# Cross-attention and FFN block: probabilities normalised before their transposes, values on four column tiles, FFN output streamed

## The chip, the cores and the metric

The kernel runs on one core of a Trainium2 chip. The metric is the device time of one execution in microseconds (us); the time of a kernel is the median of its runs. The core's engines are TensorE (PE in the rows; its weight loads are PEld), VectorE (DVE), ScalarE (ACT), GpSimd (POOL) and SyncE (SP), which only issues transfers here. Each engine runs its own list of instructions in order; they meet at semaphores.

## The reference

`x` is 4 x 1024 rows of 256 numbers in fp32. Two layers are added to it:

```python
q = (layernorm(x) @ Wq + bq)            # 16 heads of 16
k = ctx @ Wk + bk; v = ctx @ Wv + bv    # 77 keys, one head shared by all 16
p = softmax(q k^T / 4)                  # per row and head, over 77 keys
x = x + (p v) @ Wo + bo
x = x + relu(layernorm(x) @ W1 + b1) @ W2 + b2   # 256 -> 1024 -> 256
```

## The kernel before

The 4096 rows are cut into eight blocks of 512, each of four tiles of 128 rows. Block 0 and block 1 are written out, blocks 2 to 6 are one hardware loop, block 7 is written out. In the step of block i the attention of block i runs together with the FFN of block i-1. All weights and most activations are kept as two fp32r parts, a high and a low one, and a product takes three passes (high-high, low-high, high-low).

The order is written out by hand on each engine. A step has two stretches.

Eight **units**: unit k is the scores of one tile of rows for eight heads (128 x 616 numbers, 8 heads of 77 keys). TensorE makes an FFN-in chunk (`ffn_in`, 6 matmuls of 512 columns, L332), transposes the unit's scores (5, L371) and makes the scores of unit k+2 (4 matmuls of 308 columns, L315). VectorE takes the maximum of each head and subtracts it (L761, L765) into one of two buffers `s_sub`. ScalarE exponentiates the transposed scores into `pT` (L588) and makes the two outputs of the Relu (L578, L582); of two of the eight chunks GpSimd makes the high part. GpSimd makes the low part of the hidden rows (L935) and adds `b2` to the residual (L939).

Then the **rest**: the values (`values_product`, L381) multiply `pT` by a matrix whose 64 columns are the values of two heads, 32 columns, and masks that add up the probabilities, 32 columns: these are the softmax's denominators. Two such products lie side by side on two 64-column tiles of TensorE. ScalarE turns a denominator into its inverse by a logarithm and an exponential (L595, L600) and VectorE multiplies (L773). Then come FFN-out of tiles 0 and 1 (24 matmuls of 256 columns each, L284), the output projection (24), the next block's queries (12, L306), FFN-out of tile 2, the transposes of the second norm's rows (L292), the first scores of the next block, FFN-out of tile 3 and the second scores. Between the transposes and the products that use them ScalarE makes the high and VectorE the low part (L567, L731). A norm is on VectorE three small operations on 128 x 4 numbers (L715, L718, L721), then four scalings of 256 columns (L725).

PSUM's eight banks: `s_ps` (4: scores, values, queries), `t_ps` (2: transposes, projection), `g_ps` (2: FFN).

Of the kernel before, what the change touches and what calls it, by code (L numbers as in the profile page):

```python
# [55 lines left out]
POOL_HIDDEN = (2, 5)  # L56

STAT_UNITS = (1, 1, 2, 2)
X2B_UNITS = (0, 1, 2, 3)
# [4 lines left out]
UNIT_PIECES = 5  # L64
# [6 lines left out]
def xattn_ffn(nc, x, ctx, Wq, bq, Wk, bk, Wv, bv, Wo, bo, W1, b1, W2, b2, out):  # L71
# [14 lines left out]
    with stack:  # L86
# [13 lines left out]
        zero_sb = sb("zero_sb", [P, 1])  # L100
# [14 lines left out]
        s_sub = sb("s_sub", [P, 2, PW])  # L115
# [5 lines left out]
        smax = sb("smax", [P, 2, HH])  # L121

# [43 lines left out]
        kv_bias_loaded, bias_loaded, ffn_bias_loaded = sem("kv_bias_loaded"), sem("bias_loaded"), sem("ffn_bias_loaded")  # L166
        wq_loaded, wo_loaded = sem("wq_loaded"), sem("wo_loaded")
        w1_loaded, w2_loaded = sem("w1_loaded"), sem("w2_loaded")
        x_loaded, out_stored = sem("x_loaded"), sem("out_stored")
# [21 lines left out]
        h_hi_pool = sem("h_hi_pool")  # L191
# [10 lines left out]

        ROWS_AFTER = 2

        SPLIT_K = 3
# [12 lines left out]
        def block_out(tp, first=False, more=True):  # L218

            if first:  # L220
                return (g_ps, s_ps[:, 0:2, :])[tp][:, :, 0:D]
            if more:
                return t_ps[:, tp, :].rearrange("p (t d) -> p t d", d=D)
            return (t_ps, s_ps[:, 2:4, :])[tp][:, :, 0:D]

        def values_out(g, first=False):

            return g_ps[:, g, :] if first and g < 2 else s_ps[:, 3 - g, :]

        def query_bank(m):  # L230
            return 3 - m
# [3 lines left out]
        def _(eng):  # L235
# [7 lines left out]
            eng.dma_start(bq_sb[:, :], bq.rearrange("(g p) -> p g", p=GD), allow_slow_non_contiguous=True).then_inc(bias_loaded, 16)  # L243
# [11 lines left out]
            def store(i, tp):  # L255
                eng.wait_ge(out_done, 2 * i + tp + 1)
                eng.dma_start(out_blk[i][:, 2 * tp:2 * tp + 2, :],
                              x2b[:, 2 * tp:2 * tp + 2, :]).then_inc(out_stored, 16)
# [11 lines left out]
            for t in range(NT):  # L270
                eng.wait_ge(out_done, 2 * (NBLK - 1) + t + 1)
                eng.dma_start(out_blk[NBLK - 1][:, t, :], x2b[:, t, :]).then_inc(out_stored, 16)
            eng.wait_ge(out_stored, 32 * (NBLK - 1) + 16 * NT)
# [3 lines left out]
        def _(eng):  # L277
# [10 lines left out]
            def transpose_rows(src, src_done, done, i):  # L288
                for t in range(NT):
                    eng.wait_ge(src_done, 4 * i + t + 1)  # L290
                    for c in range(KC):
                        tr = nc.tensor.transpose(t_ps[:, c, t * P:(t + 1) * P],  # L292
# [4 lines left out]
            def queries(first=False, parts=range(KC)):  # L297
                for m in parts:
                    for b in (HI, LO):
                        for c in range(KC):  # L300
                            if first and m == 0:
                                eng.wait_ge((xnT_hi, xnT_lo)[b], c + 1)
                            for a in ((HI, LO) if b == HI else (HI,)):
                                if first and m == 0 and a == LO and c == 0:
                                    eng.wait_ge(w_lo, 1)
                                last = nc.tensor.matmul(s_ps[:, query_bank(m), :], wq[:, a, c, m * P:(m + 1) * P],  # L306
# [4 lines left out]
            def scores(u):  # L311
                hf, t = divmod(u, NT)
                for j in range(2):
                    for a in (HI, LO):
                        last = nc.tensor.matmul(s_ps[:, 2 * (u % 2) + j, 0:GROW],  # L315
# [5 lines left out]
            def ffn_in(i, k, ffn_before=True):  # L321

                if k < 2 and ffn_before:
                    eng.wait_ge(out_done, 2 * i - 1 + k)
# [11 lines left out]
            def ffn_out(t, out=None, waits=None):  # L336

                def hidden_rows(a, k):
                    if waits is not None and a == HI:
                        eng.wait_ge(h_lo, waits + k + 1)  # L340
                    return hT[:, a, k, t * P:(t + 1) * P]

                if out is None:
                    out = g_ps[:, t // 2, (t % 2) * D:(t % 2 + 1) * D]
                mm3(out, hidden_rows,
# [707 lines left out]
```

## Time and profile before

| | |
|---|---|
| median of 3 runs | 404.33 us (404.27 to 408.69) |
| profiled execution, its own time | 405.58 us |
| its span | 403.9 us |
| mean granted TensorE clock in it | 0.995 |
| span of blocks 2 to 6, each | 46 us |

The span is what the profile covers; the execution's own time is 1.7 us more. In the rows a group is "line engine operation out<-in, shapes, count | busy us, mean ns of one | idle time ahead and what ended it". Matmuls overlap, so that their mean is longer than the distance from one to the next; the chain of waits shows the distances.

### The profile page before, as it was taken

To read this page: it belongs to the slowest core of one execution; us is meant where nothing else is said; L and a number is where in the kernel's file an instruction comes from. 1 tells how busy PE (TensorE), PEld (TensorE's weight loads), DVE (VectorE), ACT (ScalarE), POOL (GpSimd) and SP (SyncE) were. 2 spreads that over 40 slices of the span, in tenths; PEclk is the share of its full clock that TensorE was granted. 3 is DMA by queue.
4 is the path that set the end of the run, shared out by engine and by line. 5 is a ranking of instruction groups with operands and counts; after the bars stand their busy time and mean duration, and the time that the engine had idled before them with its cause. 6 is when DMAs were issued, how large, how long until landed. Compare 5 with 4: busy or idle time off the path is not lost.

```text
span 403.9 us, 7033 instructions
## 1 busy us (share of the span) xinstructions
PE 389.5 (96%) x2508; PEld 316.1 (78%) x2508; DVE 292.1 (72%) x567; ACT 233.4 (58%) x399; POOL 160.6 (40%) x170
## 2 busy tenths in 40 slices
PE   8889699998999999999999999999999999999997
PEld 7755578857985898859985898849986799849887
DVE  4896978578875898578974898568974988636541
ACT  4578356583368545793368644693368743692460
POOL 3470529420385124830285223840286213830210
PEclk9999989999999999999999999999999999999999
DMA  4900010000200002000200002000200000000101
GB/s 123 298 7 1 2 52 0 2 2 26 80 0 2 26 5 75 0 0 26 78 0 0 0 26 78 0 0 26 78 0 0 0 26 26 0 2 2 52 2 52
DMA packets 13303, 11.85 MB, mean 29 GB/s; under 512 B 2739, under 2 KB 13031, under 8 KB 13287
## 3 DMA queue, kind: packets, MB, share of 16 engines
q1 hardware_dynamic: 12743, 11.60, 9.2%
q8 instruction: 10, 0.16, 0.2%
q10 hardware_dynamic: 544, 0.03, 0.1%
q14 instruction: 6, 0.05, 0.0%
HBM read 7.44 MB, written 4.19 MB: 29 GB/s over the span
## 4 chain that ended last, share of the span: by engine, by line
PE 81%; DVE 8%; ACT 6%; SPq 2%; DMA 1%; issue 1%; DVEq 0%; ACTq 0%
PE g_ps L332 21%; PE g_ps L284 16%; PE s_ps L381 9%; PE t_ps L371 8%; PE s_ps L315 8%; PE s_ps L306 5%; PE t_ps L284 5%; PE t_ps L292 3%; PE s_ps L284 3%; ACT rden L595 3%; DVE att L773 2%; DVE s_sub L765 1%; ACT rden L600 1%; DMA bo_bc<-in_L_xattn_bo_dram 1%; DVE smax L761 1%; DVE attT L744 1%
## 5 line engine op out<-in xcount | busy, mean ns | idle before, releaser
L332 PE MATMUL g_ps<-x2nT,w 128*128 128x512 f32 x384 | 98.6, 394 | 0.2 <-ACT h_f L582 0.2
L935 POOL TENSOR_TENSOR hT<-h_f,hT 128x512 fp32r<-128x512 f32 x56 | 72.1, 1287 | 56.8 <-ACT h_f L582 55.7
L588 ACT ACTIVATE pT<-t_ps 128x640 f32<-128x640 f32 x62 | 43.8, 706 | 63.3 <-PE t_ps L371 62.9
L332 PEld LDWEIGHTS g_ps<-x2nT,w 128*128 128x128 f32 x384 | 68.7, 188 | 13.1 <-ACT h_f L582 2.0
L284 PEld LDWEIGHTS g_ps<-w,hT 128*128 128x128 f32 x624 | 73.1, 188 | 5.4 <-issue 4.9
L284 PE MATMUL g_ps<-w,hT 128*128 128x256 f32 x624 | 75.2, 278 | 0.0
L761 DVE TENSOR_REDUCE smax<-s_ps 128x8 f32<-128x616 f32 x64 | 50.8, 794 | 22.5 <-PE s_ps L315 21.9
L765 DVE TENSOR_TENSOR s_sub<-s_ps,smax 128x616 f32<-128x616 f32 x64 | 51.2, 800 | 5.6
L381 PE MATMUL s_ps<-pT,v_cur 128*64 128x512 f32 x240 | 54.5, 598 | 0.0
L907 POOL TENSOR_TENSOR xb<-x_sb,bo_bc 128x1024 f32<-128x1024 f32 x8 | 19.1, 2383 | 86.2 <-DVE xn L725 86.2
L315 PE MATMUL s_ps<-k_cur,qT 128*128 128x308 f32 x256 | 51.1, 321 | 1.0 <-DVE qT L738 1.0
L773 DVE TENSOR_TENSOR att<-s_ps,rden 32x512 f32<-32x512 f32 x60 | 41.0, 684 | 12.4 <-ACT rden L600 11.2
L371 PE MATMUL t_ps<-ident,s_sub 128*128 128x128 f32 x310 | 44.3, 273 | 0.9 <-DVE s_sub L765 0.9
L371 PEld LDWEIGHTS t_ps<-ident,s_sub 128*128 128x128 f32 x310 | 37.0, 140 | 10.2 <-DVE s_sub L765 3.2
L582 ACT ACTIVATE h_f<-g_ps,b_sb 128x512 f32<-128x512 f32 x64 | 44.0, 687 | 1.2 <-PE g_ps L332 1.2
L572 ACT ACTIVATE qT<-s_ps,bq_sb 64x512 fp32r<-64x512 f32 x32 | 21.9, 684 | 34.0 <-PE s_ps L306 32.2
L578 ACT ACTIVATE hT<-g_ps,b_sb 128x512 fp32r<-128x512 f32 x50 | 34.2, 684 | 8.4 <-PE g_ps L332 7.9
L381 PEld LDWEIGHTS s_ps<-pT,v_cur 128*64 128x64 f32 x240 | 16.0, 136 | 29.1 <-issue 28.7
L315 PEld LDWEIGHTS s_ps<-k_cur,qT 128*128 128x128 f32 x256 | 37.5, 189 | 1.6 <-DVE qT L738 1.4
L595 ACT ACTIVATE rden<-s_ps 32x512 f32<-32x512 f32 x60 | 35.3, 589 | 2.2 <-PE s_ps L381 0.8
L939 POOL TENSOR_TENSOR x2b<-x,b_bc 128x256 f32<-128x256 f32 x32 | 24.8, 779 | 23.0 <-DMA out_dram<-x2b 23.0
L306 PE MATMUL s_ps<-xnT,wq 128*128 128x512 f32 x96 | 25.1, 410 | 2.3 <-DVE xnT L731 2.3
(97 smaller groups left out, 444.9 us busy)
## 6 DMA issues: line engine op xcount, KB each, us to landing
x_sb<-in_x_dram SPq DMA_DIRECT2D x7, 512.0 KB, 3.6
out_dram<-x2b SPq DMA_DIRECT2D x14, 256.0 KB, 2.1
w_raw<-in_L_ffn_W_dram SPq DMA_DIRECT2D x2, 1024.0 KB, 8.3
x_sb<-in_x_dram SPq DMA_DIRECT2D x2, 256.0 KB, 3.2
out_dram<-x2b SPq DMA_DIRECT2D x4, 128.0 KB, 1.7
ctx_sb<-in_ctx_dram SPq DMA_DIRECT2D x1, 308.0 KB
wq_raw<-in_L_xattn_Wq_dram SPq DMA_DIRECT2D x1, 256.0 KB, 4.6
wo_raw<-in_L_xattn_Wo_dram SPq DMA_DIRECT2D x1, 256.0 KB, 5.0
```

Of the source, the lines that this page charges most:

```text
L284: last = nc.tensor.matmul(o, lhs(a, s), rhs(b, s), start=(j == 0), stop=(j == n - 1))
L306: last = nc.tensor.matmul(s_ps[:, query_bank(m), :], wq[:, a, c, m * P:(m + 1) * P], xnT[:, b, c, :], start=(a == b == c == 0), stop=(b == ...
L315: last = nc.tensor.matmul(s_ps[:, 2 * (u % 2) + j, 0:GROW], qT[:, 2 * hf + j, t * P:(t + 1) * P], k_cur[:, a, :, :].rearrange("p h k -> p ...
L332: last = nc.tensor.matmul(g_ps[:, k % 2, :], w1[:, a, c, k * P:(k + 1) * P], x2nT[:, b, c, :], start=(a == b == c == 0), stop=(b == LO and ...
L371: last = nc.tensor.transpose(subT(first, k)[:, c * P:(c + 1) * P], s_sub[:, k % 2, c * P:(c + 1) * P], ident[:, :])
L381: last = nc.tensor.matmul(values_out(g, first)[pair * VM:(pair + 1) * VM, :], v_cur[:, q, j, :], pT[:, g // 2, q + j, :], start=(j == 0), ...
L582: nc.scalar.activation(h_f[:, k % 2, :], g_ps[:, k % 2, :], ACT.Relu, bias=b1_sb[:, k:k + 1]).then_inc(hf_done, 1)
L595: nc.scalar.activation(rden[num, g // 2, :], values_out(g, first)[den, :], ACT.Ln).then_inc(log_done, 1)
L761: nc.vector.tensor_reduce(max_of(k), scores_of(k), AX.X, ALU.max).then_inc(max_done, 1)
L765: nc.vector.tensor_tensor(s_sub[:, k % 2, 0:SROW].rearrange("p (j h k) -> p j h k", j=2, k=KEYS), scores_of(k), max_of(k).unsqueeze(3).bro ...
L773: nc.vector.tensor_tensor(att[row, g // 2, :], values_out(g, first)[pair * VM:pair * VM + 2 * DH, :], rden[row, g // 2, :], ALU.mult).then ...
L935: nc.gpsimd.tensor_tensor(hT[:, LO, k, :], h_f[:, k % 2, :], f(hT[:, HI, k, :]), ALU.subtract).then_inc(h_lo, 1)
```

## The change

- **Scores** have one place (`s_ps` banks 0 and 1) instead of two; `s_sub` has four buffers. Scores of unit u wait for the subtraction of unit u-1.
- **Softmax**: ScalarE exponentiates the rows ahead of their transposes, in `s_sub`; VectorE adds up each head (`inverse_sum`) and takes the reciprocal; GpSimd multiplies (`normalised`). TensorE transposes the finished probabilities and ScalarE only copies them.
- **Values** have no denominators: 32 columns per product, four products on four tiles of 32 columns, one bank per half of the heads. Logarithm, inverse and multiplication go, except in block 0, which keeps the old way.
- **FFN-out** of tiles 0 and 2 (in block 7's step of tile 0 alone) goes in pieces of 3 matmuls per tile into the units, two chunks behind FFN-in; tile 1 and most of tile 3 go between the other products.
- GpSimd no longer makes high parts of hidden rows. The query bias has its own semaphore and is loaded earlier; ScalarE splits all weights into parts in the units of block 0.

```diff
+RING = 4
+STAT_UNITS = (1, 2, 3, 4)
+MOMENT_UNIT = 6
+STREAMED, LAST_STREAMED = (0, 2), (0,)
-UNIT_PIECES = 5
+UNIT_PIECES = (1, 1, 1, 2, 2, 1)
...
             eng.dma_start(wq_raw[:, :, :], Wq.rearrange("(c p) n -> p c n", p=P)).then_inc(wq_loaded, 16)
+            eng.dma_start(bq_sb[:, :], bq.rearrange("(g p) -> p g", p=GD), allow_slow_non_contiguous=True).then_inc(bq_loaded, 16)
...
+            def ffn_out_streamed(i, k, tiles):
+
+                if k == 0:
+                    eng.wait_ge(out_done, 2 * i)
+                eng.wait_ge(h_lo, 8 * i + k + 1)
+                for t in tiles:
+                    ffn_out_part(t, k, k + 1)
...
+            def unit_scores(i, u):
+
+                if u == 0:
+                    eng.wait_ge(q_lo, GROUPS * (i + 1))
+                    eng.wait_ge(k_ready, i + 1)
+                else:
+                    eng.wait_ge(sub_done, 8 * i + u)
+                scores(u, 0)
+
+            def unit_transposes(i, u):
+
+                eng.wait_ge(p_done, 8 * (i - 1) + u + 1)
+                if u >= 1:
+                    eng.wait_ge(e_done, 8 * i + u)
+                transpose_unit(u)
+
+            def values_product(i, hf):
+
+                eng.wait_ge(hf_done, 8 * (i - 1) + FC - 1 + hf)
+                eng.wait_ge(e_done, 8 * i + NT * (hf + 1))
+                for j in range(2):
+                    for q in range(VQ):
+                        last = nc.tensor.matmul(g_ps[q * 2 * DH:(q + 1) * 2 * DH, hf, :], v_cur[:, q, j, 0:2 * DH],
+                                                pT[:, hf, q + j, :], start=(j == 0), stop=(j == 1),
+                                                tile_position=(0, q * 2 * DH))
+                last.then_inc(pv_ps, 1)
+
+            def step(i, more, late=0):
+
+                tiles = STREAMED if more else LAST_STREAMED
+                for k in range(FC + late):
+                    if k < FC:
...
+                        ffn_in(i - 1, k)
+                    if k >= 2:
...
+                        ffn_out_streamed(i - 1, k - 2, tiles)
+                    if k >= 3 + late:
+                        unit_transposes(i, k - 3 - late)
+                    if k >= 1:
+                        unit_scores(i, k - late)
+                if not late:
+                    ffn_out_streamed(i - 1, FC - 2, tiles)
+                unit_transposes(i, UNITS - 3)
+                eng.wait_ge(v_ready, i + 1)
+                values_product(i, 0)
+                ffn_out_streamed(i - 1, FC - 1, tiles)
+                unit_transposes(i, UNITS - 2)
+                ffn_out_part(1, 0, 3)
+                unit_transposes(i, UNITS - 1)
+                ffn_out_part(1, 3, 6)
+                values_product(i, 1)
...
+                    transpose_rows(xn, xn_done, xnT_ps, i + 1, s_ps)
+                ffn_out_part(1, 6, FC)
...
+                output(i)
...
+                    queries(False)
...
+                ffn_out_part(3, 0, 6)
+                transpose_rows(xn2, xn2_done, x2nT_ps, i, t_ps)
+                if more:
+                    unit_scores(i + 1, 0)
+                ffn_out_part(3, 6, FC)
...
+            def exponential(i, u):
+                eng.wait_ge(sub_done, 8 * i + u + 1)
+                nc.scalar.activation(s_sub[:, u % RING, 0:SROW], s_sub[:, u % RING, 0:SROW],
+                                     ACT.Exp, scale=SCALE).then_inc(exp_done, 1)
...
+            def step(i, more, late=0):
+
+                for k in range(FC + late):
+                    if k < FC:
+                        hidden_high(i - 1, k)
+                    if k >= 1 + late:
+                        exponential(i, k - 1 - late)
+                    if k < FC:
+                        hidden_whole(i - 1, k)
+                    if k >= 3 + late:
+                        transposed(i, k - 3 - late)
+                transposed(i, UNITS - 3)
+                exponential(i, UNITS - 1)
+                if more:
+                    inv_std(0, i + 1)
+                att_high(i, 0)
+                transposed(i, UNITS - 2)
+                transposed(i, UNITS - 1)
+                att_high(i, 1)
...
+            def inverse_sum(i, u):
+                eng.wait_ge(exp_done, 8 * (i - 1) + u + 1)
+                nc.vector.tensor_reduce(ssum[:, u % 2, :], s_sub[:, u % RING, 0:SROW].rearrange("p (h k) -> p h k", k=KEYS),
+                                        AX.X, ALU.add).then_inc(sum_done, 1)
+                if u >= 2:
+                    eng.wait_ge(p_done, 8 * (i - 1) + u - 1)
+                eng.wait_ge(sum_done, 8 * (i - 1) + u + 1)
+                nc.vector.reciprocal(srec[:, u % 2, :], ssum[:, u % 2, :]).then_inc(rec_done, 1)
...
+            def normalised(i, u):
+                eng.wait_ge(rec_done, 8 * (i - 1) + u + 1)
+                p = s_sub[:, u % RING, 0:SROW].rearrange("p (h k) -> p h k", k=KEYS)
+                nc.gpsimd.tensor_tensor(p, p, srec[:, u % 2, :].unsqueeze(2).broadcast_to([P, HH, KEYS]),
+                                        ALU.mult).then_inc(p_done, 1)
...
+                for k in range(FC):
+                    if k >= 2:
+                        normalised(i, k - 2)
+                    hidden_low(i - 1, k)
+                normalised(i, UNITS - 2)
+                normalised(i, UNITS - 1)
...
+                x2_plus_bias(i - 1, 2)
+                x2_plus_bias(i - 1, 3)
```

The first place is TensorE in the middle of the loop's units. Before:

```order
L371 MATMUL t_ps<-ident,s_sub 128x128 [waits e_done,sub_done]
L371 MATMUL t_ps<-ident,s_sub 128x128 x4
L315 MATMUL s_ps<-k_cur,qT 128x308 x4
L326 REGISTER_ALU
L332 MATMUL g_ps<-x2nT,w 128x512 [waits hf_done]
L332 MATMUL g_ps<-x2nT,w 128x512 x5
```

Now (L339 is FFN-in, L357 FFN-out, L397 the transposes, L324 the scores):

```order
L339 MATMUL g_ps<-x2nT,w 128x512 [waits hf_done]
L339 MATMUL g_ps<-x2nT,w 128x512 x5
L357 MATMUL s_ps<-w,hT 128x256 [waits h_lo]
L357 MATMUL s_ps<-w,hT 128x256 x5
L397 MATMUL t_ps<-ident,s_sub 128x128 [waits e_done,p_done]
L397 MATMUL t_ps<-ident,s_sub 128x128 x4
L447 REGISTER_ALU
L324 MATMUL s_ps<-k_cur,qT 128x308 [waits sub_done]
L324 MATMUL s_ps<-k_cur,qT 128x308 x3
```

The transposes wait for GpSimd's product instead of VectorE's subtraction, the scores wait at all, and six FFN-out matmuls stand in each unit.

The second place is TensorE from the last units to the end of the second values in the loop. Before the values stand together, ahead of all FFN-out of the block:

```order
L381 MATMUL s_ps<-pT,v_cur 64x512 [waits e_done,v_ready]
L381 MATMUL s_ps<-pT,v_cur 64x512 x7
L381 MATMUL s_ps<-pT,v_cur 64x512 [waits e_done]
L381 MATMUL s_ps<-pT,v_cur 64x512 x3
```

Now:

```order
L397 MATMUL t_ps<-ident,s_sub 128x128 [waits e_done,p_done]
L397 MATMUL t_ps<-ident,s_sub 128x128 x4
L487 REGISTER_ALU
L463 MATMUL g_ps<-pT,v_cur 32x512 [waits e_done,hf_done,v_ready]
L463 MATMUL g_ps<-pT,v_cur 32x512 x7
L367 REGISTER_ALU
L357 MATMUL s_ps<-w,hT 128x256 [waits h_lo]
L357 MATMUL s_ps<-w,hT 128x256 x5
```

The first half's values stand behind the transposes of unit 5; those of units 6 and 7 and FFN-out of tile 1 come between the two halves.

The third place is VectorE in a loop unit. Before, `smax`, `s_sub` and then the next unit; now the sum and the reciprocal of the unit before follow:

```order
L793 TENSOR_REDUCE smax<-s_ps 128x8 [waits score_ps]
L797 TENSOR_TENSOR s_sub<-s_ps,smax 128x616 [waits max_done]
L802 REGISTER_ALU
L803 TENSOR_REDUCE ssum<-s_sub 128x8 [waits exp_done]
L808 RECIPROCAL srec<-ssum 128x8 [waits sum_done]
L732 BN_STATS st<-x_sb 128x6
```

The statistics of the next block, two per unit in two units before, are one per unit in units 1 to 4, and the four moments moved from unit 7 to unit 6.

## Rows read from the trace of the kernel before

**Rows 1.** The page: busy time of each engine, and the chain's shares by engine.

```profile
PE 389.5 (96%) x2508; PEld 316.1 (78%) x2508; DVE 292.1 (72%) x567; ACT 233.4 (58%) x399; POOL 160.6 (40%) x170
...
PE 81%; DVE 8%; ACT 6%; SPq 2%; DMA 1%; issue 1%; DVEq 0%; ACTq 0%
```

**Rows 2.** Chain of waits, one unit of block 4's step: start us, us, what.

```profile
198.07 1.39 PE g_ps L332 x6
199.46 0.55 PE t_ps L371 x5
200.00 0.56 PE s_ps L315 x4
```

**Rows 3.** Chain of waits, rest of that step, up to the next one.

```profile
216.81 5.30 PE s_ps L381 x24
...
223.14 1.87 PE s_ps L381 x8
...
230.68 3.13 PE t_ps L284 x24
...
236.63 2.74 PE g_ps L284 x24
...
244.12 1.39 PE g_ps L332 x6
```

**Rows 4.** Timeline, weight loads of the values: start us, us, engine line.

```profile
216.74 0.20 PEld L381 LDWEIGHTS s_ps<-pT,v_cur 128*64 128x64 f32 x4 [0.17 <-issue]
...
217.22 0.14 PEld L381 LDWEIGHTS s_ps<-pT,v_cur 128*64 128x64 f32 x2 [0.29 <-issue]
```

**Rows 5.** Groups by shape, whole span: subtraction, Exp, statistics, two GpSimd operations.

```profile
L935 POOL TENSOR_TENSOR hT<-h_f,hT 128x512 fp32r<-128x512 f32 x56 | 72.1, 1287 | 56.8 <-ACT h_f L582 55.7
...
L765 DVE TENSOR_TENSOR s_sub<-s_ps,smax 128x616 f32<-128x616 f32 x64 | 51.2, 800 | 5.6
...
L588 ACT ACTIVATE pT<-t_ps 128x640 f32<-128x640 f32 x62 | 43.8, 706 | 63.3 <-PE t_ps L371 62.9
...
L705 DVE BATCH_NORM_STATS2 st<-x_sb 128x6 f32<-128x256 f32 x32 | 11.8, 414 | 4.3 <-DMA x_sb<-in_x_dram 4.3
...
L914 POOL TENSOR_TENSOR k_cur<-k_rep,k_mask 128x308 fp32r<-128x308 f32 x16 | 10.9, 701 | 21.2 <-DVE xn L725 17.3 <-DVE k_rep L877 4.0
```

**Rows 6.** Timeline of VectorE, second norm and last low halves of that step.

```profile
237.54 0.16 DVE L715 SCALAR_TENSOR_TENSOR y<-rstd 128x4 f32<-128x4 f32 x1
...
238.13 1.38 DVE L725 TENSOR_SCALAR xn<-x,mv,istd 128x256 f32<-128x256 f32 x4
239.54 1.53 DVE L738 SCALAR_TENSOR_TENSOR qT<-s_ps,bq_sb,qT 64x512 fp32r<-64x512 f32 x2
```

**Rows 7.** Timeline, block 0: weights' low parts beside a norm, then its transposes.

```profile
41.27 3.78 POOL L944 TENSOR_TENSOR w<-w_raw,w 128x512 fp32r<-128x512 f32 x3 [12.18 <-ACT w L667]
41.32 1.28 DVE L715 SCALAR_TENSOR_TENSOR y<-rstd 128x4 f32<-128x4 f32 x1
...
45.58 1.30 PE L292 MATMUL t_ps<-ident,xn 128*128 128x128 f32 x7 [1.60 <-DVE xn L725]
```

**Rows 8.** Page: granted clock in 40 slices of 10.1 us; timeline: two waits in block 0.

```profile
PEclk9999989999999999999999999999999999999999
...
11.99 2.10 ACT L572 ACTIVATE qT<-s_ps,bq_sb 64x512 fp32r<-64x512 f32 x3 [1.17 <-DMA bo_bc<-in_L_xattn_bo_dram]
...
51.02 2.38 PE L306 MATMUL s_ps<-xnT,wq 128*128 128x512 f32 x6 [2.25 <-DVE xnT L731]
```

**Rows 9.** FFN-in starting in block 1's, 2's and 7's step, and at the end.

```profile
56.41 2.92 PE L332 MATMUL g_ps<-x2nT,w 128*128 128x512 f32 x12
...
106.00 1.39 PE g_ps L332 x6
...
336.18 1.39 PE g_ps L332 x6
...
378.15 11.81 PE g_ps L332 x48
```

More of the change, by code:

```diff
@@ L295, in transpose_rows, with queries @@
                             tr.then_inc(done, 1)
-            def queries(first=False, parts=range(KC)):
+            def queries(out_first, waits=False, parts=range(KC)):
                 for m in parts:
@@ L314, in scores @@
                     for a in (HI, LO):
-                        last = nc.tensor.matmul(s_ps[:, 2 * (u % 2) + j, 0:GROW],
+                        last = nc.tensor.matmul(s_ps[:, bank + j, 0:GROW],
                                                 qT[:, 2 * hf + j, t * P:(t + 1) * P],
@@ L334, in ffn_in, with ffn_out @@
                 last.then_inc(h_ps, 1)
[L336 to L345, printed above, removed]
-                    lambda b, k: w2[:, b, k, :], range(FC)).then_inc(y_ps, 1)
+            def ffn_out(t, waits):
+                for k in range(FC):
+                    for a, b in PASSES:
+                        if waits and a == b:
+                            eng.wait_ge(h_lo, 8 * (NBLK - 1) + k + 1)
+                        last = nc.tensor.matmul(s_ps[:, t, 0:D], hT[:, a, k, t * P:(t + 1) * P], w2[:, b, k, :],
+                                                start=(k == 0 and a == b), stop=(k == FC - 1 and b == LO))
+                last.then_inc(y_ps, 1)
             def ffn_out_part(t, lo, hi):
@@ L361, in output_half @@
                     for a, b in PASSES:
-                        last = nc.tensor.matmul(block_out(t // 2, first, False)[:, t % 2, :],
+                        last = nc.tensor.matmul(block_out(t // 2, True)[:, t % 2, :],
                                                 attT[:, a, c, t * P:(t + 1) * P], wo[:, b, c, :],
@@ L443, in step @@
-            def step(i, more, second=False):
-                if second:
-                    second_units()
-                else:
-                    for k in range(UNITS):
-                        ffn_in(i - 1, k)
-                        unit(i, k)
-                eng.wait_ge(v_ready, i + 1)
-                for g in range(VB):
-                    if g % 2 == 0:
-                        eng.wait_ge(e_done, 8 * i + NT * (g // 2 + 1))
-                    values_product(g, 0)
-                    values_product(g, 1).then_inc(pv_ps, 1)
-                    if more and g == ROWS_AFTER:
-                        transpose_rows(xn, xn_done, xnT_ps, i + 1)
-                eng.wait_ge(h_lo, 8 * i)
-                if second:
-                    ffn_out_part(0, 6, FC).then_inc(y_ps, 1)
-                else:
-                    ffn_out(0)
+                queries(True, parts=(0,))
@@ L522, in _ @@
             eng.wait_ge(w_hi, 1)
-            queries(True)
+            queries(True, True)
             for b in range(NB):
@@ L539, in _ @@
             first_step()
-            step(1, True, True)
+            step(1, True, 1)
             with eng.Fori(2, NBLK - 1) as i:
@@ L634, in step @@
-            def step(i, more, second=False):
-                if second:
-                    for k in range(3):
-                        hidden(0, k)
-                for k in range(UNITS):
-                    exponential(i, k)
-                    if not second:
-                        hidden(i - 1, k)
-                    elif k + 3 < FC:
-                        hidden(0, k + 3)
+                    denominators_log(g)
+                    denominators_inverse(g)
+                for hf in range(HALVES):
+                    eng.wait_ge(att_done, 4 * hf + 4)
+                    nc.scalar.activation(attT[:, HI, hf, :], att[:, hf, :], ACT.Copy).then_inc(att_hi, 1)
@@ L645, in step @@
                 if more:
                     inv_std(0, i + 1)
-                for g in range(VB):
-                    denominators_log(i, g)
-                    if not more and g == VB - 1:
-                        att_high(i, 0)
-                    denominators_inverse(i, g)
-                    if more and g == ROWS_AFTER:
-                        rows_high(xnT, xnT_ps, xnT_hi, i + 1)
-                if more:
-                    att_high(i, 0)
+                att_high(i, 0)
+                transposed(i, UNITS - 2)
```

443 lines of the change are left out of this document (206 added, 237 removed).

## The prediction, made before the changed kernel ran

> **What bounds the kernel now.** I read the page's busy shares first, then its chain of waits, then the chain row by row, then the groups of equal instructions, and last the timeline around each place that the change touches. TensorE is busy 96% of the span, the next engine (VectorE) 72%, and 81% of the chain is TensorE [rows 1]. The chain over one block of the loop shows a TensorE that never waits: the first FFN product of one block begins at 198.07 and that of the next at 244.12, with 46.05 us of its own work between [rows 2, 3]. So a block costs what TensorE streams, plus whatever wait a new order puts in. The reader is to see three parts in it: eight units (an FFN-in chunk 1.39, five transposes 0.55, four score products 0.56 [rows 2]), the values (5.30 + 1.87 = 7.17 us [rows 3]), and the rest.
>
> **Values.** Today 16 products of 64 columns, which the trace shows as 32 matmuls per block [rows 3]. One matmul holds its tile for 0.43 us: weight loads come in groups, at 216.74 (the first two groups' four, loaded ahead) and next at 217.22, two of them; eight matmuls take 1.87 us, so four groups of two [rows 3, 4]. The change has again 32 matmuls per block, now on four tiles. If four run at once, one half of the heads is four groups again, 1.87 us, and a block 3.74: **3.43 us less**. Ends: no gain (four tiles at the rate of two) and 3.43; I take 3.43, since the two tiles already overlap fully [rows 4]. The Trainium skill (TensorE: Matmul & The Clock Gate, "Measured speedup vs the span model") gives 3.07x for four row tiles at 512 columns, not 4x. By that figure a block would save 2.6 us rather than 3.4, and the whole come out about 5 us later, an estimate from that page; no run here has shown four tiles.
>
> **Units.** FFN-out products (256 columns) cost 2.74/24 = 0.114 us each [rows 3]. Six per unit are now streamed behind each FFN-in chunk, so a unit is 1.39 + 0.68 + 0.55 + 0.56 = 3.2 us instead of 2.5; the same work leaves the stretch behind the values, so this is a move and no cost. What must fit under 3.2 us:
> - VectorE: maximum and subtraction 0.80 each [rows 5], the new sum, bounded by the same 0.80 (as many elements, but from SBUF), the reciprocal of 8 numbers about 0.16 like the small operation at 237.54 [rows 6], one statistics 0.41 [rows 5]: 2.95.
> - ScalarE: two Relu, Exp and the new copy, none over 0.71 [rows 5]: 2.8.
> - GpSimd: 1.29 for the low half and the new product of 616 elements. By the rows of 308 and of 512 elements (2.28 and 2.51 ns per element [rows 5]) that is 1.40 to 1.55; I take 1.4, the nearer shape (a mask spread over 77 keys). Sum 2.7 to 2.85.
> All fit, and the transposes of unit k-3 have over a microsecond of slack behind the product. The scores of a unit wait for the subtraction of the unit before: 0.2 + 0.82 + 0.80 = 1.8 us after those scores, with 2.6 us of other TensorE work between. So TensorE sets the unit.
>
> **New waits in a block**, counted from its first FFN-in. The last scores end at 22.1.
> (a) Transposes of unit 5: VectorE does the four moments behind subtraction 6, so sum 5 and its reciprocal end near 22.0, GpSimd's product at 23.3; TensorE stands there at 22.8. **0.5 us.**
> (b) Behind the values, the streaming of k = 7 and tile 1 covers the products of units 6 and 7. The second values end at 31.3; high half 0.6 and low half 0.7 of the attention follow at 32.8, when TensorE has just done eight transposes and six FFN-out products (32.9): no wait. The next rows' norm is three small VectorE operations, each with two SBUF inputs, next to a busy GpSimd. The trace shows what that does: 1.28 us instead of 0.16 while GpSimd subtracts weights [rows 6, 7]. Here they wait for a product (1.4) and two bias additions, so the rows are ready near 30.4 instead of 28.4; TensorE takes them at 31.3. Hidden, with 0.9 us left.
> (c) The output product ends at 36.05. Today the second norm's rows are ready 5.7 us later (233.81 to 239.51 [rows 3, 6]) and 24 FFN-out products cover that. Now 18 stand there: 2.81 + 2.05 = 4.9. With 0.1 for a later VectorE, TensorE waits **0.3 us** around the transposes.
> (d) The scores of unit 0 now wait for all four low halves of the queries, which VectorE makes after the rows: 1.53 us for the two last [rows 6], while TensorE needs 0.2 for the last transposes. **1.35 us** idle. Before, unit 0 needed only the first two, and 24 products stood ahead of unit 1.
> Waits 2.2, saving 3.43: a block of 46.05 - 1.25 = **44.8 us**. Both (c) and (d) are cover that is gone: 18 products stand where 24 did, and 6 where 24 did.
>
> **Start, block 1, last block.**
> - The query bias loads ahead of the others and no longer waits with bo; ScalarE stood 1.17 us for that transfer until 11.99 [rows 8], a part of it with its product still under way. Ends 0 and -1.2, I take -0.6. Its issue moves ahead of those of bk and bv on SP's queue; the keys, which need these, are behind TensorE's transposes and queries, so I cost it at nothing. Were that cover gone it would cost one issue, under a microsecond.
> - All weight pieces are split within the first units. The three small operations from 41.32 on run beside 3.78 us of weight subtractions; without them they cost 3 x 0.2 instead of 3.8 with the hand-overs, and the transposes that stood for them until 45.58 start earlier [rows 7]: -3.1. ScalarE has a second piece in two units, 0.6 us over the 1.6 of a unit; it catches up before unit 7.
> - After that TensorE stood 2.25 us, and then its granted clock was 8 tenths in the one slice from 50.5 to 60.6 (9 in the others): part of it ran at 1.2 instead of 2.4 GHz. Six query matmuls took 2.38 us there against 1.39 for six FFN-in matmuls of the same columns [rows 2, 8]. Now TensorE would stand about 1.2 us, as VectorE gets there sooner and the warming matmuls ahead are the same; the stand of 1.60 us ahead of 45.58 [rows 7] lies in a slice of 9. Ends 0 and -1.0 for these six, a little more with the transposes behind them; I take -1.0.
> - Block 1 begins its scores late (its own variant): without the 5 us of the old waits at its end, but with a unit that has no FFN-in chunk to cover (a), which is then 2.5 us. From 56.41 to 106.00 [rows 9] it took 49.5; 48.5 is left: -1.0.
> - Blocks 2 to 6: 5 x -1.25 = -6.25.
> - Last block: 41.97 (336.18 to 378.15 [rows 9]). It loses the ScalarE/VectorE tail of logarithms, inversions and multiplications between them, keeps waits of 0.8 and 0.4 and streams one tile: 40.4, -1.6. The last FFN is the same.
> Sum -13.5: the span of 403.9 becomes 390.3, the profiled execution's 405.6 becomes 392.0. That execution is 1.25 above the median of 404.33, so the median comes out at 390.8: **391 us, 3.3% faster**.
>
> **Rivals.**
> 1. *Four tiles run at the rate of two* (passes of one product in a row block the queue, or the four input streams do). Everything else holds: 7 blocks x 3.43 = +24: **415 us, slower by 2.6%**. It decides once eight matmuls on four tiles take over 3.4 us instead of 1.87. Against it: groups of two start together although each product is two matmuls in the program's order [rows 4]. For it: nothing here has four. 0.10.
> 2. *The token-major chain sets the unit.* The reciprocal stands behind the sum and GpSimd is nearly always busy. If it is held like the small operations of [rows 7], for half a product on average, VectorE's 2.95 becomes 3.6, 0.4 over the unit. Six units in a block pay: 7 x 2.4 = +17, **408 us, no difference**. The same if GpSimd's product costs over 1.9. Against it: the reciprocal has one SBUF input, and subtractions beside GpSimd's work stay at 0.80 [rows 5]. The Trainium skill (SBUF — State Buffer) says that a VectorE instruction with at most one SBUF input outside the 2-port modes doesn't contend with GpSimd. By that rule the case falls away; the rows of the subtraction agree, none shows a reciprocal. 0.12.
> 3. *The waits at the block's end are larger.* In (b) only 0.1 us separates the attention's low half from TensorE, and 0.9 the rows. If both chains come out 1 us longer, a block is 45.8 and the time **397 us**. For it: each link was counted at its shortest hand-over. 0.14.
> 4. *The waits vanish in part*, because the clock or VectorE's order gives more: **386**. 0.04.
>
> **Chances.** The forecast 0.60 (by itself 386 to 396), rivals 0.10, 0.12, 0.14, 0.04. The range takes in rivals 3 and 4 and the lower part of 2: 385 to 403. A difference of 2%, about what a measurement tells from no change, is below 396.2 or above 412.4. Faster: the forecast but for its upper edge, rival 4, a third of rival 3: 0.64. Slower: rival 1 and a unit far over 3.6: 0.12. Within: 0.24.
>
> **What would show it.** Eight values matmuls on four tiles in 0.43 us per four; FFN-in chunks 3.2 us apart in the loop; a product on GpSimd of 1.2 to 1.55 us; loop period 44.8 with two visible TensorE waits, on the product of unit 5 and on the query's low half; small norm operations of over a microsecond in each block but xn ahead of TensorE; in the first block small operations of 0.16. Wrong would be: a values stretch of 3.4 us or more for each half (rival 1), units over 3.4 us with TensorE waiting on the product or the subtraction (rival 2), a wait ahead of the output product (rival 3).

## The result and the profile after

The median is 400.65 us after and 405.22 before (four executions each, in turn on one chip): ratio 0.988, 95% interval 0.983 to 0.992. **1.2% faster, where 3.3% was forecast.** The profiled execution took 401.59, its span 399.9. Executions of either kernel differ by up to 5 us with the mean granted clock of TensorE; at 0.999 or 1.00 before took 403.8 to 404.2 (four of the 46 executions beside the experiments) and after 398.9 to 399.4 (three of nine): 5 us.

The page after:

```profile
PE 375.3 (94%) x2508; PEld 313.9 (79%) x2508; DVE 311.7 (78%) x623; ACT 226.5 (57%) x385; POOL 212.9 (53%) x211
...
PEclk9789999999999999999999999999999999999999
...
PE 50%; POOL 21%; DVE 15%; issue 8%; ACT 4%; DMA 1%; SPq 0%; POOLq 0%; DVEq 0%; ACTq 0%
```

TensorE gave up 14 us of busy time, but the profiled span only 4 us (403.9 to 399.9), and the chain, 81% TensorE in [rows 1], now runs through GpSimd for a fifth. Shares of a chain aren't waits, though: where two engines are equally late it may follow either. What TensorE waits for in the loop stands in its timeline (start us, us, ..., [idle before <-releaser]):

```profile
219.04 0.87 PE L357 MATMUL s_ps<-w,hT 128*128 128x256 f32 x6
220.34 0.77 PE L397 MATMUL t_ps<-ident,s_sub 128*128 128x128 f32 x5 [0.43 <-POOL s_sub L971]
221.03 1.92 PE L463 MATMUL g_ps<-pT,v_cur 128*32 128x512 f32 x16
...
237.85 1.38 DVE L752 TENSOR_SCALAR xn<-x,mv,istd 128x256 f32<-128x256 f32 x4
...
238.34 1.40 PE L301 MATMUL t_ps<-ident,xn 128*128 128x128 f32 x8
240.86 0.84 PE L324 MATMUL s_ps<-k_cur,qT 128*128 128x308 f32 x4 [1.12 <-DVE qT L765]
```

The two waits that stand in brackets are (a) and (d) of the forecast. Wait (c) is there too, inside the row of the eight transposes: they begin at 238.34, while VectorE's four scalings of the rows (`xn`) run until 239.23, and go on in pairs 0.32 us apart, as the scalings do. In all_three below, where nothing holds the scores behind them, the eight take 1.15 us to the scores. Before, TensorE came to them later and needed 0.80 (239.20 to the scores at 240.00):

```profile
239.20 1.04 PE L292 MATMUL t_ps<-ident,xn 128*128 128x128 f32 x8
240.00 0.82 PE L315 MATMUL s_ps<-k_cur,qT 128*128 128x308 f32 x4
```

So (c) is 0.35. Sixteen values matmuls on four tiles go by in 1.86 us, where eight took 1.87 in [rows 3]. A block lasts 45.40 (six starts of FFN-in: 106.04, 151.45, ..., 333.04), forecast 44.8, before 46.04.

Block 1, of which there is one, lost most. Its chain of waits, one of three such stretches:

```profile
62.15 0.80 DVE s_sub L797
62.95 0.71 DVE ssum L803
...
63.68 0.21 DVE srec L808
...
63.97 1.22 POOL s_sub L971
65.18 1.24 POOL hT L965
...
66.47 0.99 PE s_ps L357 x6
```

TensorE had ended its FFN-in chunk at 65.38. The streamed FFN-out product waits for the hidden low half (hT L965), which stands in GpSimd's queue behind the product of a unit whose scores came late. All its waits in block 1, by what they waited for (total us, times, longest), against 1.7 + 0.2 in the kernel before:

```profile
PE s_ps L357 <- POOL hT L965: 3.8, 3, 2.0
PE s_ps L324 <- DVE qT L765: 2.0, 2, 1.1
PE t_ps L397 <- POOL s_sub L971: 0.6, 2, 0.3
```

The start depends on the clock. By stretches (PE, PEld, DVE, ACT and POOL busy, granted clock, DMA), of the profiled execution and then of the experiment values_by_tile, whose start is the same program:

```profile
16.00:18.00 2.00, 2.00 (x11) 2.00 (x10) 1.97 (x3) 0.00 (x0) 0.00 (x0) 0.50 1.15 261
```

```profile
16.00:18.00 2.00, 2.00 (x19) 1.96 (x19) 1.93 (x4) 0.44 (x1) 0.11 (x1) 1.00 1.14 284
```

At clock 0.50 (1.2 of 2.4 GHz) TensorE is as busy and does 11 matmuls for 19. FFN-in first starts at 53.96 in the one and at 51.12 in the other:

```profile
51.12 2.96 PE L339 MATMUL g_ps<-x2nT,w 128*128 128x512 f32 x12
```

### The profile page after: what moved, and what is told of

Read it like the earlier page. It is cut to its first block, busy times and chain, and to the rows that moved or that the text cites. A ratio compares the mean times of both kernels' runs of the same rounds, so it can differ in the third digit from the quotient of the medians.

```text
span 399.9 us, 7147 instructions
## 1 busy us (share of the span) xinstructions
PE 375.3 (94%) x2508; PEld 313.9 (79%) x2508; DVE 311.7 (78%) x623; ACT 226.5 (57%) x385; POOL 212.9 (53%) x211
## 4 chain that ended last, share of the span: by engine, by line
PE 50%; POOL 21%; DVE 15%; issue 8%; ACT 4%; DMA 1%; SPq 0%; POOLq 0%; DVEq 0%; ACTq 0%
POOL s_sub L971 11%; POOL hT L965 10%; PE s_ps L357 10%; PE g_ps L339 9%; PE g_ps L463 6%; PE t_ps L378 5%; PE t_ps L397 5%; DVE qT L765 5%; PE s_ps L324 4%; PE s_ps L349 3%; PE g_ps L315 2%; DVE xn L752 2%; DVE s_sub L797 2%; DVE smax L793 2%; PE s_ps L301 2%
## 5 line engine op out<-in xcount | busy, mean ns | idle before, releaser
L357 PEld LDWEIGHTS s_ps<-w,hT 128*128 128x128 f32 x672 | 89.4, 188 | 15.8 <-issue 6.7
L357 PE MATMUL s_ps<-w,hT 128*128 128x256 f32 x672 | 97.9, 286 | 3.8 <-POOL hT L965 3.8
L339 PE MATMUL g_ps<-x2nT,w 128*128 128x512 f32 x384 | 98.6, 397 | 0.0
L971 POOL TENSOR_TENSOR s_sub<-s_sub,srec 128x616 f32<-128x616 f32 x56 | 68.2, 1218 | 36.9 <-DVE srec L808 36.8
L965 POOL TENSOR_TENSOR hT<-h_f,hT 128x512 fp32r<-128x512 f32 x56 | 72.2, 1289 | 18.7 <-ACT h_f L600 18.7
L339 PEld LDWEIGHTS g_ps<-x2nT,w 128*128 128x128 f32 x384 | 69.0, 188 | 14.6 <-ACT h_f L600 1.7
L594 ACT ACTIVATE hT<-g_ps,b_sb 128x512 fp32r<-128x512 f32 x64 | 44.1, 689 | 50.7 <-PE g_ps L339 48.8
L324 PE MATMUL s_ps<-k_cur,qT 128*128 128x308 f32 x256 | 52.5, 328 | 8.3 <-DVE qT L765 8.3
L618 ACT ACTIVATE pT<-t_ps 128x640 f32<-128x640 f32 x56 | 39.4, 704 | 22.8 <-PE t_ps L397 22.8
L397 PE MATMUL t_ps<-ident,s_sub 128*128 128x128 f32 x310 | 45.2, 277 | 4.3 <-POOL s_sub L971 3.6
L324 PEld LDWEIGHTS s_ps<-k_cur,qT 128*128 128x128 f32 x256 | 39.3, 195 | 11.3 <-DVE qT L765 10.4
L803 DVE TENSOR_REDUCE ssum<-s_sub 128x8 f32<-128x616 f32 x56 | 43.8, 782 | 3.3 <-ACT s_sub L613 3.3
L397 PEld LDWEIGHTS t_ps<-ident,s_sub 128*128 128x128 f32 x310 | 35.2, 142 | 8.1 <-POOL s_sub L971 5.3
L613 ACT ACTIVATE s_sub<-s_sub 128x616 f32<-128x616 f32 x56 | 39.6, 708 | 1.2 <-DVE s_sub L797 1.2
L589 ACT ACTIVATE qT<-g_ps,bq_sb 64x512 fp32r<-64x512 f32 x24 | 16.4, 685 | 24.4 <-PE g_ps L315 23.9
L463 PE MATMUL g_ps<-pT,v_cur 128*32 128x512 f32 x224 | 26.9, 598 | 0.0
L378 PE MATMUL t_ps<-wo,attT 128*128 128x256 f32 x168 | 21.0, 281 | 0.0
```

What stands on the lines that cost most here:

```text
L324: last = nc.tensor.matmul(s_ps[:, bank + j, 0:GROW], qT[:, 2 * hf + j, t * P:(t + 1) * P], k_cur[:, a, :, :].rearrange("p h k -> p (h k)") ...
L339: last = nc.tensor.matmul(g_ps[:, k % 2, :], w1[:, a, c, k * P:(k + 1) * P], x2nT[:, b, c, :], start=(a == b == c == 0), stop=(b == LO and ...
L357: last = nc.tensor.matmul(ffn_bank(t // 2)[:, (t % 2) * D:(t % 2 + 1) * D], hT[:, a, k, t * P:(t + 1) * P], w2[:, b, k, :], start=(k == 0 ...
L397: last = nc.tensor.transpose(subT(first, k)[:, c * P:(c + 1) * P], s_sub[:, k % RING, c * P:(c + 1) * P], ident[:, :])
L463: last = nc.tensor.matmul(g_ps[q * 2 * DH:(q + 1) * 2 * DH, hf, :], v_cur[:, q, j, 0:2 * DH], pT[:, hf, q + j, :], start=(j == 0), stop=(j ...
L594: nc.scalar.activation(hT[:, HI, k, :], g_ps[:, k % 2, :], ACT.Relu, bias=b1_sb[:, k:k + 1]).then_inc(h_hi, 1)
```

## The experiments

The kernel before ran beside each. Unless said otherwise an edit is made to the changed kernel; "+" lines are the edited one's.

**changed_again**: no edit.

> The changed kernel once more, as the base for the others. Theory A: the low granted clock between 16 and 24 us in the profile of the changed kernel (0.50 and 0.66 there) is a state of that execution alone: here the executions end near 399.5 where the mean clock is 1.00 and 2 to 3 us later where it is below 0.99, and the profile may show block 0 without it. Theory B: it belongs to the new order of the start: every profile shows it, and the first FFN-in begins near 54 again.

400.13 us. The five executions had clocks 0.983 to 1.00 and took 404.0 to 398.9. The profile shows the low clock again, in a stretch that begins later (0.63 in 18 to 20 us, 0.50 in 20 to 24), behind the same stand of 0.74 us, at 16.82. It also has 0.57 and 0.58 in 8 to 12 us, behind a stand of 1.90 us for a transfer, so that a mean clock alone doesn't tell which stand it was. Of the eleven profiles of the changed kernel and its edits that have this stand (0.72 to 0.74), four show the fall behind it: Theory A, a state of the execution, worth 3 to 5 us.

**pool_order** (GpSimd, block 1 alone; the left-over product follows the loop):

```
-                    if k >= 2:
-                        normalised(i, k - 2)
+                    if k >= 2 + late:
+                        normalised(i, k - 2 - late)
                     hidden_low(i - 1, k)
```

> In block 1 alone, GpSimd makes each low half of the hidden rows ahead of the product that waits for a reciprocal of a later unit; the rest is unchanged. Theory A (the 3.6 us that block 1 lost against the forecast is GpSimd's queue: a low half stands behind a product that waits): the three TensorE waits of 1.09, 0.65 and 2.04 us ahead of streamed FFN-out products go, block 1 takes 48.5 instead of 52.1, the time is 3.5 us less, about 397.1. Theory B (GpSimd simply has too much to do in block 1, or the products are late at the transposes instead): the waits move to the transposes, and under 1 us is won.

397.64 us. The three waits for hT are gone and the chunks 3.23 apart instead of up to 4.6. Block 1 takes 50.86; with the same early start and the old order it takes 52.96 (values_by_tile): 2.1 won, 3.5 expected, so Theory A had the place and not the size. The rest is one wait further on, and what it does to the clock:

```profile
75.86 0.83 PE L324 MATMUL s_ps<-k_cur,qT 128*128 128x308 f32 x4 [0.19 <-DVE s_sub L797]
78.42 1.32 PE L397 MATMUL t_ps<-ident,s_sub 128*128 128x128 f32 x5 [1.73 <-POOL s_sub L971]
79.67 2.99 PE L463 MATMUL g_ps<-pT,v_cur 128*32 128x512 f32 x16
```

After the 1.73 us the clock was 0.61 and 0.53 for 4 us; five transposes took 1.32 (0.77 at full clock), the values 2.99 (1.92).

**query_order**:

```
 unit_scores, u == 0:
-                    eng.wait_ge(q_lo, GROUPS * (i + 1))
+                    eng.wait_ge(q_lo, GROUPS * i + 2)
 VectorE's step:
-                    query_low(i + 1, (2, 3))
+                    query_low(i + 1, (2,))
                 rows_low(x2nT, x2nT_hi, x2nT_lo, i, t_ps)
+                    query_low(i + 1, (3,))
 (and q_lo for all four ahead of the second FFN-in chunk)
```

> The scores of unit 0 wait for the first two low halves of the queries only; VectorE makes the third ahead of the rows' low halves and the fourth behind them, and the second FFN-in chunk waits for the fourth, whose bank it takes. Theory A (the wait of 1.12 us ahead of the scores of unit 0 is the loop's cost of having moved all four low halves ahead): the wait goes in all six blocks, the loop's period falls from 45.40 to 44.3, the time is 6.5 us less, about 394. Theory B (the wait is only moved: the maximum of unit 0 comes later than before, counted from the first FFN-in, and the first transposes or the second chunk stand instead): the period stays over 45.0 and under 2.5 us is won.

396.48 us. The period is 44.57, -0.84: Theory A, with 0.3 short, because the first FFN-in chunk now stands 0.3 us for its rows' low halves (twelve matmuls 3.24 instead of 2.96). In block 1 the guard was put too early and TensorE waited 2.25 us at it.

**values_by_tile**:

```
-                for j in range(2):
-                    for q in range(VQ):
+                for q in range(VQ):
+                    for j in range(2):
```

> The same eight values products of a half, but ordered by tile: both products of one tile follow each other, instead of one product of each of the four tiles. Theory A (products run together only where neighbours in the program lie on different tiles): of 16 matmuls of 0.43 us only the last of a tile and the first of the next overlap, 13 steps instead of 4, a half takes 5.6 us instead of 1.85, a block 7.5 more and seven blocks 52 more: about 452. Theory B (every tile has a line of its own that fills whatever the order): a half stays at 1.85 and the time at 400.7.

400.40 us. A half took 1.88 (16 matmuls in the chain of waits): Theory B. The four tiles fill side by side whatever the order of the products.

**moments_behind** (VectorE, unit 6):

```
-                    if more and u == MOMENT_UNIT:
-                        moments(0, i + 1)
                     inverse_sum(i, u - 1)
+                    if more and u == MOMENT_UNIT:
+                        moments(0, i + 1)
```

> VectorE does the four moments of the next rows behind the sum and reciprocal of unit 5 instead of ahead of them; nothing else. Theory A (the wait ahead of the transposes of unit 5 is the moments alone): the product of unit 5 is 0.35 us earlier, the wait of 0.43 in the loop shrinks to 0.1, five blocks give 1.7; in block 1, where the unit has no FFN-in chunk and GpSimd's queue is late already, under 0.5. Sum 2: from 400.1 to 398. Theory B (something else is last there, such as GpSimd behind its low half): the wait stays and the time is the same.

398.37 us. Wait (a) is 0.16 instead of 0.43, the period 45.14. Theory A; block 1 was unchanged.

**all_three** (the three edits, the guard of block 1 at its third chunk):

> GpSimd's order of block 1, the order of the queries' low halves (with the wait of block 1 put at its third chunk, the first that needs those banks) and the moments behind the sum, together. Theory A (the forecast failed by these waits, and they lie one after another): the loop's period is 45.40 - 0.84 - 0.4 = 44.15, below the forecast of 44.8; block 1 loses 2.1 by GpSimd's order, 0.8 and 1.1 by the queries, 1.7 by the moments' wait and up to 1.9 by the clock that fell after it, and takes 46 to 48; the span is 398.2 - 6 - 6 = 386 and the time 387 to 389. Theory B (under the removed waits lie others, VectorE's and GpSimd's queues): the sum of the single gains is not reached, over 392.

388.92 us, 0.962 of before (0.958 to 0.966). Period 44.30, block 1 47.1: Theory A. The edits taken singly give 2.1, 6 x 0.84 and 5 x 0.26 on spans, 8.4; together it is 398.2 - 387.0 = 11.2. The surplus is in block 1, which loses 5.9 us instead of 2.9: waits that hid each other go, and with them the half clock that values_by_tile and pool_order have there and this profile has not (1.00 throughout). Left there is 1.48 us for the product of unit 5.

**values_two_tiles** (as many products, the second half of them on the tiles of the first; half the attention's rows aren't computed):

```
-                for j in range(2):
-                    for q in range(VQ):
+                for q, j in ((0, 0), (1, 0), (0, 1), (1, 1), (2, 0), (3, 0), (2, 1), (3, 1)):
+                    row = q % 2 * 2 * DH
```

> The values' products of the third and fourth 32 columns go to the tiles of the first two (so half the rows of the attention are not computed), which leaves as many matmuls on two tiles only. It prices the four-wide values. Theory A (the second pair of tiles is what halves the values, and TensorE sets the end there): a half takes 3.43 to 3.7 instead of 1.85, a block 3.2 to 3.7 more, the time 400 + 7 x 3.4 = 424. Theory B (part of the gain was lost again, since waits of the block's end shrink when the values take longer): under 18 us more.

424.09 us. The chain of waits has both halves of a block:

```profile
229.44 3.56 PE g_ps L463 x16
237.16 3.56 PE g_ps L463 x16
```

The period is 48.81: 3.41 us per block for four tiles against two, all on the path (Theory A). That is the term of the forecast (3.43), and rival 1's 415 was reckoned with the same number.

**not_streamed** (tiles 0 and 2 whole, behind the units):

```
-                tiles = STREAMED if more else LAST_STREAMED
+                tiles = () if more else LAST_STREAMED
+                    ffn_out_part(0, 0, FC)   (ahead of tile 1)
+                    ffn_out_part(2, 0, FC)   (behind the values)
```

> Tiles 0 and 2 of the FFN output are computed behind the units, as one piece each, instead of six matmuls in each unit (blocks 1 to 6). It prices the streaming. Theory A (a unit without them holds 2.5 us of TensorE work, and VectorE's 3.0 for maximum, subtraction, sum, reciprocal and statistics then sets it): FFN-in chunks of the loop 3.0 us apart instead of 3.23, TensorE waits 0.5 in each, 3 to 4 us more per block, about 420. Theory B (the units are TensorE's in both orders): FFN-in chunks 2.55 apart and the time within 2 us of 400.

420.97 us, period 48.80, Theory A. Chunks are 2.9 apart, since VectorE fills a unit without a gap:

```profile
168.04 0.78 DVE L798 TENSOR_REDUCE smax<-s_ps 128x8 f32<-128x616 f32 x1
168.93 0.80 DVE L802 TENSOR_TENSOR s_sub<-s_ps,smax 128x616 f32<-128x616 f32 x1
169.64 0.78 DVE L808 TENSOR_REDUCE ssum<-s_sub 128x8 f32<-128x616 f32 x1
170.53 0.20 DVE L813 RECIPROCAL srec<-ssum 128x8 f32<-128x8 f32 x1
170.65 0.38 DVE L737 BATCH_NORM_STATS2 st<-x_sb 128x6 f32<-128x256 f32 x1
170.94 0.78 DVE L798 TENSOR_REDUCE smax<-s_ps 128x8 f32<-128x616 f32 x1
```

170.94 - 168.04 = 2.90, the 2.95 of the forecast. Streaming puts TensorE work under it; without it the changed kernel is slower than the one before (405.09 beside it).

**four_edits** (all_three, and on TensorE):

```
+                eng.wait_ge(v_ready, i + 1)
+                values_product(i, 0)
                 unit_transposes(i, UNITS - 3)
-                eng.wait_ge(v_ready, i + 1)
-                values_product(i, 0)
```

> The kernel with all three edits, and in every block the values of the first half stand ahead of the transposes of unit 5 on TensorE instead of behind them. Theory A (the waits of 1.48 us in block 1 and of 0.16 in the loop ahead of those transposes are time in which TensorE has the values to do): both go, 1.48 + 5 x 0.16 = 2.3 less, about 386.7, and the loop's period 44.15. Theory B (the wait reappears one step later, at the transposes of unit 6 or at the attention's high half on ScalarE, which now stands ahead of the copy of unit 5): the time stays within 0.5 of 388.9 or rises.

398.85 us, period 45.60: 1.3 us per block lost where 0.16 was to be won. Its timeline, TensorE's new wait and what led to it:

```profile
170.39 0.70 ACT L620 ACTIVATE pT<-t_ps 128x640 f32<-128x640 f32 x1 [2.62 <-PE t_ps L397]
170.99 0.71 ACT L615 ACTIVATE s_sub<-s_sub 128x616 f32<-128x616 f32 x1
...
171.73 0.80 DVE L805 TENSOR_REDUCE ssum<-s_sub 128x8 f32<-128x616 f32 x1 [1.89 <-ACT s_sub L615]
...
174.19 0.76 PE L397 MATMUL t_ps<-ident,s_sub 128*128 128x128 f32 x5 [1.14 <-POOL s_sub L974]
```

ScalarE's exponential of unit 7 (L615) stands behind its copy of unit 5 (L620), which the moved values delay; ScalarE idles 2.62 us, the last 1.5 of them with the rows of that exponential ready (subtraction 7 ended at 168.83).

**four_edits_warm** (and, in block 0, ahead of the scores of unit 1):

```
+            keep_warm(7, g_ps[:, 0, :])
```

> As four_edits, with seven matmuls of 128 columns without a use put on TensorE into the stand of 0.74 us ahead of the scores of unit 1 in block 0. Theory A (the fall of the granted clock to 0.50 that some executions show from 15 us on comes from that stand): no execution has a mean clock under 0.995, all lie within 1 us of each other, and the fastest equals that of four_edits. Theory B (the clock falls whatever TensorE does there): a part of the executions, about one in four as so far, still has 0.983 to 0.991 and is 3 to 4 us longer.

396.79 us, all six executions between 396.5 and 397.3 with clock 1.00; four of the six of four_edits beside it were at 0.991 or less. With exp_ahead that is 12 of 12; of the 49 executions of kernels with the stand 16 were at 0.991 or less. Theory A: the stand is a cause of the fall, not in every execution. The added matmuls also change the small waits behind that stand, which no run separates.

**pieces_late** (one weight piece in each of five units, three behind the attention, as before):

```
-UNIT_PIECES = (1, 1, 1, 2, 2, 1)
+UNIT_PIECES = (0, 1, 1, 1, 1, 1)
+                for k in range(5, len(pieces)):
+                    weight_high(k)
```

> The changed kernel with ScalarE's splitting of the weights as before: one piece in each of five units of block 0 and three pieces behind the attention, instead of all eight within the units. It undoes that part of the start alone. Theory A (forecast, 3.1 us): the three small operations of the norm in block 0 stand beside GpSimd's subtractions again, 1.3 us each, the first FFN-in begins 3 us later (54.2 instead of 51.1 where the clock is full), the time is 403. Theory B (the start is paced by something else, such as the attention of block 0): under 1 us.

403.70 us; at a clock of 0.995 or 0.996 402.8 to 403.7, where the changed kernel has 399.7 and 400.1: 3.4 us, Theory A. The edit undoes more than was said, though. In its profile TensorE's stand ahead of the next queries is back, with a clock of 0.50 behind it:

```profile
53.58 2.75 PE L315 MATMUL s_ps<-xnT,wq 128*128 128x512 f32 x6 [2.25 <-DVE xnT L760]
```

So it tests the second and third terms of the start together (3.1 and 1.0), not the pieces alone. VectorE's small operation in it, and in the changed kernel:

```profile
43.89 1.27 DVE L744 SCALAR_TENSOR_TENSOR y<-rstd 128x4 f32<-128x4 f32 x1
```

```profile
43.67 0.15 DVE L742 SCALAR_TENSOR_TENSOR y<-rstd 128x4 f32<-128x4 f32 x1
```

**exp_ahead** (four_edits_warm, and on ScalarE):

```
-                transposed(i, UNITS - 3)
                 exponential(i, UNITS - 1)
+                transposed(i, UNITS - 3)
```

> As four_edits_warm, with ScalarE's exponential of unit 7 ahead of its copy of unit 5's transposes instead of behind it. Theory A (moving the values ahead of those transposes cost 8 us because that exponential stood on ScalarE behind a copy that now comes 1.6 us later, and with it the product of unit 7, the norm's small operations beside GpSimd, and the rows): the wait of 1.14 us at the transposes of unit 7 and the waits behind it go, the loop's period falls from 45.59 to 44.15, the time is 387, or 386.5 to 388.5. Theory B (the copy of unit 5 itself, or the high half of the attention that now stands ahead of it, is what is late): the period stays over 44.8, the time over 391.

388.64 us, 0.955 of before (0.951 to 0.959), period 44.23: two lines on another engine give the 8 us back (Theory A). Against all_three's 388.92 the fourth edit is worth nothing that can be measured. All six executions had a clock of 1.00, against five of six in all_three.

## Why the prediction was right in sign and too large

By its terms (values_by_tile, whose clock is full in block 0, span 398.2, against the forecast 390.3):

| term | forecast | measured |
|---|---|---|
| values, per block | -3.43 | -3.46; 3.41 by undoing |
| waits (a), (c), (d), per block | 0.5, 0.3, 1.35 | 0.59, 0.35, 1.37 |
| TensorE's own stream, per block | 0 | +0.5 |
| blocks 2 to 6 | -6.25 | -2.9 (45.45 each) |
| block 1 | -1.0 | +3.5 (49.43 to 52.96) |
| start | -4.7 | -5.3 (56.41 to 51.12) |
| last block | -1.6 | -1.5 |
| last FFN | 0 | +0.5 |

The stretches go from one start of FFN-in in the timeline to the next; the prediction's 49.5 for block 1 took one end from the timeline (56.41) and one from the chain (106.00, in the timeline 105.84).

- **Block 1 was the failed step.** The prediction priced the uncovered wait (a) there at 2.5 us and put GpSimd's queue of that variant at nothing. In that queue each low half stands behind a product that comes a unit later: three waits of 3.8 us in all for `hT`, and 4.5 us more than forecast, over half of the miss of 7.9. Taking the queue away (pool_order) wins 2.1, and what is left shows up as (a), 1.73 instead of 2.5. The rest of the 5.9 us that all_three wins back in this block is the chain of waits for product and queries and the clock behind it: in values_by_tile the granted clock fell behind the 2.01 us wait for `hT` at 78.42 (0.85, 0.50 and 0.79 from 78 to 84 us), while the profile of the changed kernel stayed at 1.00 and took 52.08.
- **"A move and no cost"** was the mis-sized term of the loop. 96 FFN-out matmuls advance TensorE by 11.9 us (12.49 less wait (a)) against 11.2 before, 0.124 each for 0.117; other products give 0.2 of the 0.7 back. Five blocks of 0.5, with waits 0.15 larger than forecast, are the 3.3 us by which the loop misses. not_streamed has 0.124 too, so being cut in pieces is not the cause. The last FFN, the same 48 and 96 matmuls with nothing between them, is longer as well, first before and then after:

```profile
377.98 11.97 PE L332 MATMUL g_ps<-x2nT,w 128*128 128x512 f32 x48
389.80 11.47 PE L284 MATMUL s_ps<-w,hT 128*128 128x256 f32 x96
```

```profile
373.40 12.30 PE L339 MATMUL g_ps<-x2nT,w 128*128 128x512 f32 x48
385.54 11.68 PE L349 MATMUL s_ps<-w,hT 128*128 128x256 f32 x96
```

  From one start to the next the 48 take 12.14 instead of 11.82. So it is not the new order of the products either; every kernel with the change has it, and the cause stays open.
- **Values, streaming, units, waits**: right. GpSimd's product took 1.22 us (ends 1.40 and 1.55), the sum 0.78, the reciprocal 0.20. Rival 2's hold of the reciprocal does not occur, although eight of the 56 run wholly beside a GpSimd operation. Of the three small operations of the next rows' norm the last takes 1.07 as said, the other two 0.11 and 0.16. The four that scale the rows take 2.95 together instead of 1.38 in [rows 6], which the prediction had not seen; it is still hidden.
- **Start**: right, term by term by the traces: TensorE's work behind block 0's attention starts 0.5 earlier (the bias, 0.6; no run undoes it alone), from there to the next queries it is 3.2 less (the pieces, 3.1), and from these to FFN-in 1.6 (the clock, 1.0), as the first six take 1.67 instead of 2.38 in [rows 8]. The clock's fall at 15 us, which the text did not foresee, cost the profiled execution 2.8.
- **Rivals**: 1, 2 and 4 did not happen. 3 had nearly the right size (397) and the wrong place: not the attention or the rows at a block's end, but a queue of block 1 and TensorE's stream. The time is 9.7 above the forecast: 7.9 by the spans in the table, and the rest by the executions from which the medians come. It lies inside the range by the range's width alone; what filled it was not among its reasons.

## What to carry to other kernels

When work moves between engines, walk the queue of each engine that now does two jobs, once for every variant of the step: what stands behind an operation that waits is as late as that operation (GpSimd in block 1, ScalarE in four_edits). The order of work, almost all of it on VectorE and GpSimd, was worth 11 us here, twice what the change itself gave. A stand of TensorE under a microsecond can cost several by the clock in some executions; look at the granted clock of each before explaining a difference.

## What the runs showed of the hardware

- Four 32-column tiles start together every 0.43 us, as two of 64 do; sixteen matmuls take 1.85 us on four tiles and 3.56 on two, 1.92 times the rate, and the order of the products did not matter. The Trainium skill (TensorE: Matmul & The Clock Gate, "Measured speedup vs the span model") gives 3.07x for four row tiles. By that figure the prediction estimated 2.6 us less per block; it was 3.46. No run here has one tile.
- Beside GpSimd's work a tensor_scalar of 256 numbers, one SBUF input and two scalars, takes 0.79 us (the median of the 32 of the first norm, most of them beside it) instead of 0.41 (the 32 of the second norm, none beside it), while a reciprocal keeps its 0.20 and a maximum its 0.80. The Trainium skill (SBUF — State Buffer, "Who interferes with whom") has the pair of ports locked against operations with two SBUF inputs or in a 2-port mode. The small operations and the reciprocal agree with that; the scalings agree if they run in such a mode, which no row shows. The forecast had applied the rule to the small operations only.
- The same stand of 0.74 us was followed by half the clock in four of eleven profiles (changed kernel and edits), for some 3.4 us in one and some 6.8 us in three, and by nothing in the others.
